# Three gather buffers, index and local-end loads two groups ahead, and feature loads and stores taken in turn

### What does this kernel compute?

```python
q = (x @ Wq + bq).reshape(n, H, C)      # n = 3125, H = 4, C = 64
k = (x @ Wk + bk).reshape(n, H, C)
v = (x @ Wv + bv).reshape(n, H, C)
e = (edge_attr @ We).reshape(-1, H, C)  # edge_attr: 50000 x 194
kj = k[src] + e
vj = v[src] + e
logits = jnp.einsum('ehc,ehc->eh', q[dst], kj) / np.sqrt(C)
m = jax.lax.stop_gradient(jax.ops.segment_max(logits, dst, num_segments=n))
ex = jnp.exp(logits - m[dst])
denom = jax.ops.segment_sum(ex, dst, num_segments=n)
a = ex / (denom[dst] + 1e-16)
agg = jax.ops.segment_sum(vj * a[:, :, None], dst, num_segments=n)
return agg.reshape(n, H * C) + x @ Ws + bs
```

### Which lines change?

- `work` has three group buffers instead of two, with their own gather semaphores; the gather of pair p of group u waits for the sums of group u-3 instead of u-2. `si` has three buffers also.
- Index and local ends of group u+2 (before: u+1) are loaded in stage u; the local ends of a group in one DMA instead of two, behind a wait for `hotT` of group u.
- SyncE takes one pair's two feature loads and one pair's store in turn, instead of ten feature loads and then five stores.
- Two tile numbers are read at once for a pair's feature loads, and window numbers on TensorE and ScalarE, without the run-time bounds check.
- The loop body holds six stages instead of two; three stages before and five behind it are written out, with the closing half stage.
- The mask of the chain pass is BF16 instead of F32, and `tri` and `ones` are made in the last node blocks instead of in the setup.

Arguments that only pass the new buffer number along are left out here.

```diff
+RING = 3
...
-             "chain_mask": keep("chain_mask", [CR, CH, T]), "chain_new": keep("chain_new", [H, T]),
+             "chain_mask": keep("chain_mask", [CR, CH, T], BF16), "chain_new": keep("chain_new", [H, T]),
...
-        self.si = sb("si", [P, 2, G], U32)
+        self.si = sb("si", [P, RING, G], U32)
...
-    def tile_of(self, sp, u, i, p):
-        col = self.column(u, i, p)
-        col = slice(col, col + 1) if isinstance(u, int) else ds(col, 1)
-        return sp.value_load(self.k["slots"][0:1, 0, col], min_val=0, max_val=T - 1)
+    def columns(self, u):
+        return slice(u * G, (u + 1) * G) if isinstance(u, int) else ds(u * G, G)
+
+    def tiles_of(self, u, p):
+
+        return self.nc.values_load_multi_w_load_instructions(
+            self.k["slots"][0:1, 0, self.columns(u)].rearrange("o (i q) -> o i q", i=2)[:, :, p],
+            engines=(mybir.EngineType.SP,), min_val=0, max_val=T - 1,
+            skip_runtime_bounds_check_because="slot_rows counts at most T begins, less one, and not below 0")[1]
 
     def rows_of_nodes(self, sp, u, par):
-        for i in range(2):
-            lo = self.column(u, i, 0)
-            rows = self.tables["local"][lo:lo + PAIRS] if isinstance(u, int) else self.tables["local"][ds(lo, PAIRS)]
-            sp.dma_start(self.drow[i * WIN:(i + 1) * WIN, par], rows[None].to_broadcast([WIN, PAIRS, P])
-                         ).then_inc(self.s_dr[par], 16)
-
-    def index(self, sp, u, par):
-        col = slice(u * G, (u + 1) * G) if isinstance(u, int) else ds(u * G, G)
-        sp.dma_start(self.si[:, par], self.k["src_col"][:, col]).then_inc(self.s_index[par], 16)
+        rows = self.tables["local"][self.columns(u)].rearrange("(i q) e -> i (q e)", i=2)
+        sp.dma_start(self.drow[:, par].rearrange("p q e -> p (q e)"),
+                     rows[:, None].to_broadcast([2, WIN, PAIRS * P])).then_inc(self.s_dr[par], 16)
+
+    def index(self, sp, u, ring):
+        sp.dma_start(self.si[:, ring], self.k["src_col"][:, self.columns(u)]).then_inc(self.s_index[ring], 16)
 
     def features(self, sp, u, par, p):
-        for i in range(2):
-            t = self.tile_of(sp, u, i, p)
+        for i, t in enumerate(self.tiles_of(u, p)):
             sp.dma_start(self.ft[:, par, i, p],
                          self.a["ft"][ds(t, 1)].rearrange("o r c e -> r (o c) e")).then_inc(self.s_ft[par][p], 16)
...
-        FIRST_SKIP = 2 * G // SC
+        FIRST_SKIP = RING * G // SC
...
-        work = sb("work", [P, 2, 2, PAIRS, SLOT])
+        work = sb("work", [P, RING, 2, PAIRS, SLOT])
...
-            stage(0, 0, 0, True, False)
-            stage(1, 1, 0, True, True)
-            stage(2, 0, 1, True, True)
-            with eng.Fori(1, HALVES // 2 - 1) as i:
-                stage(i * 2 + 1, 1, i, True, True)
-                stage(i * 2 + 2, 0, i + 1, True, True)
-            stage(HALVES - 1, 1, HALVES // 2 - 1, True, True)
-            stage(HALVES, 0, HALVES // 2, False, True)
+
+            LOOPS = (HALVES - RING) // (2 * RING)
+            for u in range(RING):
+                stage(u, u % 2, u // 2, u % RING, u // RING, True, u > 0)
+            with eng.Fori(0, LOOPS) as it:
+                for u in range(RING, 3 * RING):
+                    stage(it * (2 * RING) + u, u % 2, it * RING + u // 2, u % RING, it * 2 + u // RING, True, True)
+            for u in range(RING + 2 * RING * LOOPS, HALVES):
+                stage(u, u % 2, u // 2, u % RING, u // RING, True, True)
+            stage(HALVES, HALVES % 2, HALVES // 2, HALVES % RING, HALVES // RING, False, True)
+
+        def behind(ring, n):
+            return (ring - n) % RING
...
-            return eng.value_load(k["slots"][0:1, 1, col], min_val=0, max_val=NW - 1)
+            return nc.values_load_multi_w_load_instructions(
+                k["slots"][0:1, 1, col], engines=(eng,), min_val=0, max_val=NW - 1,
+                skip_runtime_bounds_check_because="a slot less its tile is at least 0 and below NW by slot_rows")[1][0]
...
-            def stage(u, par, half2, has_a, has_c):
+            def stage(u, par, half2, ring, third, has_a, has_c):
                 if has_c:
-
                     sp.wait_ge(s_ee, u * PAIRS)
-                if has_a and not is_last(u):
-                    load_next(u, par)
-                if has_c and not early(u, 2):
-                    for p in range(PAIRS - 2, PAIRS):
-                        store(u - 2, par, p)
-                if has_c:
-                    for p in range(PAIRS - 2):
-                        store(u - 1, 1 - par, p)
-
-            def load_next(u, par):
-                loads.index(sp, u + 1, 1 - par)
-                loads.rows_of_nodes(sp, u + 1, 1 - par)
+                if isinstance(u, int) and u == 0:
+                    loads.index(sp, 1, 1)
+                    loads.rows_of_nodes(sp, 1, 1)
+                if not isinstance(u, int) or u + 2 < HALVES:
+                    loads.index(sp, u + 2, behind(ring, 1))
+                    sp.wait_ge(s_hotT, u + 1)
+                    loads.rows_of_nodes(sp, u + 2, par)
                 for p in range(PAIRS):
-                    loads.features(sp, u + 1, 1 - par, p)
+                    if has_a and not is_last(u):
+                        loads.features(sp, u + 1, 1 - par, p)
+                    if has_c and p:
+                        store(u - 1, 1 - par, p - 1)
+                    elif has_c and not early(u, 2):
+                        store(u - 2, par, PAIRS - 1)
 
             stages(sp, stage)
-            for p in range(PAIRS - 2, PAIRS):
-                store(HALVES - 1, 1, p)
+            store(HALVES - 1, 1, PAIRS - 1)
...
-                wait_alone(pool, s_index[par], half2 * 16 + 16, s_ppassed)
+                wait_alone(pool, s_index[ring], third * 16 + 16, s_ppassed)
                 for p in range(PAIRS):
-                    if not early(u, 2):
-
-                        wait_alone(pool, s_sum, u * PAIRS + (p + 1 - 2 * PAIRS), s_ppassed)
+                    if not early(u, RING):
+
+                        wait_alone(pool, s_sum, u * PAIRS + (p + 1 - RING * PAIRS), s_ppassed)
                     for i in range(2):
                         g = i * PAIRS + p
-                        nc.gpsimd.indirect_dma_start(work[:, par, i, p, KAT:SLOT], None, tables["kv"],
-                                                     bass.IndirectOffsetOnAxis(si[:, par, g:g + 1], 0),
+                        nc.gpsimd.indirect_dma_start(work[:, ring, i, p, KAT:SLOT], None, tables["kv"],
+                                                     bass.IndirectOffsetOnAxis(si[:, ring, g:g + 1], 0),
                                                      bounds_check=NP - 1, oob_is_err=False
-                                                     ).then_inc(s_g[par][p], 16)
+                                                     ).then_inc(s_g[ring][p], 16)
...
-                v.wait_ge(s_dr[par], use * 32)
+                v.wait_ge(s_dr[par], use * 16)
```

More of the change, by code:

```diff
@@ L94, in kernel_program @@
         keep = lambda name, shape, dt=F32: ctx.enter_context(nc.sbuf_tensor(name, shape, dt))
-        k = {"ident": keep("ident", [P, P]), "tri": keep("tri", [P, P]), "ones": keep("ones", [P, P]),
+        k = {"ident": keep("ident", [P, P]),
              "rows": keep("rows", [P, NB, 2], U32),
              "chain_rows": keep("chain_rows", [CR, CH], I32),
-             "chain_mask": keep("chain_mask", [CR, CH, T]), "chain_new": keep("chain_new", [H, T]),
+             "chain_mask": keep("chain_mask", [CR, CH, T], BF16), "chain_new": keep("chain_new", [H, T]),
              "head_row": keep("head_row", [H, H, CR])}
@@ L130, in kernel_program @@
         chain_pass(nc, a, tables, k, 2, ((k["x1"], blocks(tables["skip"])),), then=(weights[0:2 * WEIGHTS_EARLY], s_wx))
-        k.update(scores=keep("scores", [P, NB, XN]),
+        k.update(tri=keep("tri", [P, P]), ones=keep("ones", [P, P]), scores=keep("scores", [P, NB, XN]),
                  perm=keep("perm", [P, TX], U32), expert=keep("expert", [1, TX], I32))
@@ L177, in __enter__ @@
         self.ft = sb("ft", [EDR, 2, 2, PAIRS, 2, P])
-        self.si = sb("si", [P, 2, G], U32)
+        self.si = sb("si", [P, RING, G], U32)
         self.drow = sb("drow", [P, 2, PAIRS, P], BF16)
         self.s_w = sem("weights")
-        self.s_index, self.s_dr = ([sem(f"{n}{i}") for i in range(2)] for n in ("index", "drow"))
+        self.s_index = [sem(f"index{i}") for i in range(RING)]
+        self.s_dr = [sem(f"drow{i}") for i in range(2)]
         self.s_ft = [[sem(f"features{i}_{p}") for p in range(PAIRS)] for i in range(2)]
@@ L323, in pool_work @@
                                                  ).then_inc(s_slotrows, 16)
-            c.after(nc.gpsimd.memset(k["ones"][:], 1.0))
-            c.after(nc.gpsimd.affine_select(out=k["tri"][:], in_=k["ones"][:], compare_op=ALU.is_ge, fill=0.0,
-                                            base=0, pattern=[[1, P]], channel_multiplier=-1))
```

(65 more changed lines are left out.)

### What did one profiled run look like?

How to read it: one execution, slowest core, us unless ns; L and a number is a source line. 1 busy time by engine, 2 the same in 40 slices (tenths; PEclk the granted TensorE clock), 3 DMA queues, 4 the chain that set the end, 5 groups by cost and what they waited for, 6 DMA issues and landing times. The chain is left out here.

```text
span 2309.1 us, 52666 instructions
## 1 busy us (share of the span) xinstructions
PE 1974.4 (86%) x9157; PEld 1205.0 (52%) x9158; DVE 1647.8 (71%) x2878; ACT 1409.6 (61%) x5010; POOL 1234.7 (53%) x1271
## 2 busy tenths in 40 slices
PE   5889999999999995677999999999999842489886
PEld 2356555555655552333565555555565522456664
DVE  7678888887887885586888888888888728622221
ACT  1238887887888885122688888888788826211111
POOL 4256655655665562364666656666565427055554
PEclk9999999999999997699999999999999955599998
DMA  5668888888888884565888888888888666523332
GB/s 172 171 213 253 254 253 251 251 250 250 257 250 247 256 253 140 184 184 146 257 258 258 251 258 249 250 259 252 244 260 255 212 193 155 168 48 52 54 52 36
DMA packets 346240, 476.53 MB, mean 206 GB/s; under 512 B 66943, under 2 KB 279399, under 8 KB 346186
## 3 DMA queue, kind: packets, MB, share of 16 engines
q0 software_dynamic: 87648, 237.00, 38.1%
q1 hardware_dynamic: 257726, 238.12, 32.7%
q10 hardware_dynamic: 812, 0.83, 0.1%
HBM read 399.50 MB, written 94.38 MB: 214 GB/s over the span
## 5 line engine op out<-in xcount | busy, mean ns | idle before, releaser
L888 POOL DMA_INDIRECT e_work<-kv_table,e_si x880 | 899.9, 1023 | 597.3 <-PE e_ps_s L934 324.8
L907 PE MATMUL e_ps_e<-e_we,e_ft 112*128 112x256 f32 x3520 | 886.3, 395 | 63.3 <-DMA e_ft<-in_ft 37.0
L987 ACT ACTIVATE e_work<-e_work 128x64 f32<-128x64 f32 x3520 | 888.4, 335 | 11.3
L907 PEld LDWEIGHTS e_ps_e<-e_we,e_ft 112*128 112x128 f32 x3520 | 639.2, 191 | 285.6 <-issue 148.0
L1044 DVE TENSOR_TENSOR e_work<-e_work,e_ps_e 128x1024 f32<-128x1024 f32 x440 | 533.9, 1213 | 44.4 <-DMA e_work<-kv_table,e_si 42.9
L1055 DVE TENSOR_TENSOR e_prod<-e_work,e_ps_q 128x512 f32<-128x512 f32 x440 | 297.9, 677 | 95.1 <-issue 93.8
L919 PE MATMUL e_ps_q<-q,e_hotT 64*128 x880 | 306.7, 429 | 15.5 <-issue 13.4
L1005 ACT COPY e_q_odd<-q 64x256 f32 x440 | 176.8, 402 | 220.6 <-issue 190.2
L934 PE MATMUL e_ps_s<-e_work,e_seg 128*64 128x264 f32 x1760 | 300.3, 420 | 11.7 <-issue 11.7
L922 PE MATMUL e_ps_q<-e_q_odd,e_hotT 64*128 64x256 f32 x880 | 306.9, 429 | 0.0
L1062 DVE TENSOR_REDUCE e_lg<-e_prod 128x8 f32<-128x512 f32 x440 | 299.3, 680 | 3.0
(11 more groups left out here) (259 smaller groups left out, 1668.1 us busy)
## 6 DMA issues: line engine op xcount, KB each, us to landing
e_ft<-in_ft SPq DMA_DIRECT2D x880, 112.0 KB
partials<-e_res SPq DMA_DIRECT2D x440, 132.0 KB
e_drow<-local_dst SPq DMA_DIRECT2D x176, 80.0 KB
e_work<-kv_table,e_si POOLq DMA_INDIRECT x880
kv_table<-first_outs SPq DMA_DIRECT2D x25, 256.0 KB
kv_table<-middle_outs SPq DMA_DIRECT2D x25, 256.0 KB
w<-in_w1x SPq DMA_DIRECT2D x8, 512.0 KB, 10.3
w<-in_w2x SPq DMA_DIRECT2D x8, 512.0 KB, 9.6
```

The lines of the kernel that those rows point to most:

```text
L888: nc.gpsimd.indirect_dma_start(work[:, par, i, p, KAT:SLOT], None, tables["kv"], bass.IndirectOffsetOnAxis(si[:, par, g:g + 1], 0), bounds ...
L907: mm = nc.tensor.matmul(ps_e[:, pair_slot(par, p), i], ft[:, par, i, p, c], we[:, c], start=(c == 0), stop=(c == 1))
L987: mul = nc.scalar.activation(row[:, h * HW:h * HW + C], row[:, VAT + h * C:VAT + (h + 1) * C], ACT.Copy, scale=row[:, h * HW + C:(h + 1) * ...
```

### How long did it take before?

| | us |
|---|---|
| median of 3 runs | 2314.47 (2313.47 to 2319.22) |
| profiled execution, its own time | 2311.24 |
| its span | 2309.1 |
| TensorE matmul busy | 1974.4 (86%) |
| VectorE busy | 1647.8 (71%) |
| ScalarE busy | 1409.6 (61%) |
| GpSimd busy | 1234.7 (53%) |

### What was expected?

SyncE's queue was taken to bound the edge passes at about 17.2 us a group, then TensorE at 16.5; saving 0.6 to 0.7 us in each of 88 groups, about 55 us, gave 2260 us, between 2222 and 2292.

### Faster or slower?

The kernel now needs 9.8% more time.

The changed kernel takes 2548.53 us (median of 4 runs, 2536.61 to 2575.72) against 2316.84 us before (2313.47 to 2319.71): a ratio of 1.0983, with an interval of 1.094 to 1.1027. The ratio and its interval leave out the run of 2575.72 us, which lies 1.5% above the fastest and counts as slow. The kernel is slower by 232 us, outside the range and on the other side of the forecast. The profiled execution took 2549.65 us, its span was 2547.9 us.

The account below looks back on a forecast made before the run.

Parts of the forecast that it names:

- the prediction's term for SyncE: SyncE's queue in the edge passes: one local-ends load fewer and five paired, unchecked reads save 2 to 4 us a group.
- The way to slower: Edge passes: feature loads behind stores awaiting ScalarE's evacuation, six-stage body; features 1 us late per group give about 2350 us.
- SyncE set the pace: Edge passes before the change: SyncE's queue hardly rests and sets the pace, about 17.2 us a group.
- TensorE binds behind it: Edge passes after the change: TensorE binds, with VectorE nearly as full; 16.5 us a group taken.
- TensorE's limit: Per group in the edge passes: 15.75 us for five pairs plus two transposes of 0.27 and 0.23 us, together 16.25 us.
- The long loop body: Edge-pass loop: a body six stages long, named within the strongest way to slower, with no time of its own.
- The third gather buffer does little: Edge-pass gathers: a third buffer brings little, since gathers were hardly waited for; no time given.
- The sum of the other parts: Edge passes: 0.6 to 0.7 us saved in each of 88 groups, minus each pass's first and last, about 55 us.

### Why was the prediction wrong?

- **The main cause.** The local ends of a group (160 KB in 128 packets) became one DMA whose source has a dimension of two outermost. By its semaphore updates it ran on two DMA engines: one came at once, the other two 7.64 and 8.38 us after its issue, and at most 4 packets were in flight instead of some 11. The first feature loads issued behind it landed 6.79 us after their issue instead of 3.81. In the new order these loads could not start earlier, for ahead of them SyncE waits for a store whose sums TensorE makes only behind the previous features. So each late landing delayed the next group's loads as well, and the median group took 19.4 us instead of 17.1. With the local ends in two DMAs and all else as changed the kernel took 2276.6 us instead of 2548.5; with the stores one pair later and still one DMA, 2316.5 us (a single run); with both undone, 2265.9 us. The whole loss needs both: either one undone takes the 232 us away, though the single DMA still costs some 50 us of the gain when the stores come later.
- **The step that failed** was the prediction's term for SyncE: "two loads of local ends become one" was counted as an issue saved, by its time in the queue. What the DMA engines do with the transfer was not asked. That one edit, put into the kernel before by itself, made it 44 us slower (2363.9 us), though it saves an issue in each of 88 groups.
- **The way to slower was named, and sized too low.** The prediction feared that each feature load stands behind a store that waits for ScalarE's evacuation, and took 1 us for a group, 2350 us in all. It has the place right. But the waits form a loop (features, sums, evacuation, store, next features), and the lower clock adds to the price. Instead of 1 us late in a group, against the kernel before 2.65 us were lost in each of 88: 135 us of added idle time of TensorE, and 99 us of added busy time for the same matmuls, with 255 us at the lower clock instead of 24.
- **That SyncE set the pace, and that TensorE binds behind it, fits the runs.** The prediction added up 16.25 us a group as TensorE's limit and took 16.5 as likely. With two DMAs and all else as changed the groups inside a round of the loop took 16.1 us, against 17.1 before, so the added-up limit was 0.15 us too high; TensorE was busy 583 of 600 us, and VectorE no longer waited for local ends (33 us in 500 before). No run made SyncE's issues cheaper by themselves, so its share is not shown apart.
- **The long loop body was named and not priced.** Six stages written out in the kernel before cost 40 us (2359.4 us): SyncE stood 3.4 to 4.3 us at each of ten jumps back, 37 us in all, where a jump took 0.23 us before. Instruction packets rose from 54 to 216 over the program.
- **"The third gather buffer does little"** was too low. With it VectorE's joins did not wait for gathers at all in 600 us, without it 20 us, and the median group took 16.1 instead of 16.5 us. In this kernel it needs six stages in the body, and that costs more: with two DMAs the time was 2276.6 us with three buffers and six stages, and 2260.5 us with two and two. The buffer and the longer body were not changed apart in the new order.
- **The sum of the other parts came out.** With two DMAs, two gather buffers and a body of two stages, the kernel keeps the cheaper reads, the turn of loads and stores and the local ends two groups ahead, and saves 58 us; the forecast was 55. Its median group took 16.5 us, as forecast. The parts were not run one by one, the smaller chain mask and the moved constants included.

That the 37 us at the jumps back make most of the 40 us is an estimate by their size; no run separates them from fetches within the body. That the number of DMA engines and not the number of DMAs matters is read from the semaphore updates and packets; one DMA spread over 16 engines was not run.

### What carries over to other kernels?

Before two DMAs are merged, look at the outermost dimension of both sides: here a merged transfer with two there was cheaper to issue (0.66 instead of 1.15 us) and made what was queued behind it land later. When a queue takes loads and stores in turn, follow each store back to what makes its data; if that needs a load further back in the same queue, there is a loop, and its length is the least time of a round, so let the stores lag until it has slack. A third buffer that triples the loop body has the code to pay for.

### What was not expected of the hardware?

- A DMA of 160 KB that by its semaphore updates ran on two engines held up loads of another kind (features 6.79 instead of 3.81 us to landing) and gathers of another queue (6.13 instead of 4.64 us; in the old order 5.22 us, with waits of 43.4 instead of 9.0 us in 500).
- Behind an idle wait of 3.88 us TensorE ran at its lower clock: eight feature matmuls took 3.78 instead of 1.99 us. The granted clock over 600 us was 0.91, and 0.99 where the waits were gone.
- A body of two stages was fetched once and then ran without fetches through the pass; one of six stages was fetched again in each round (216 packets instead of 54), with 3.3 to 5.0 us at each jump back on SyncE and ScalarE, and some 0.2 us on VectorE and GpSimd.
